# One block instead of three for attention, routing and experts, with a longer lead and whole-row scatters

## The edit

The three blocks become one. `attention` now returns a function for each engine, which `feed_forward` calls first and goes on from; what used to be a barrier is now a wait on the semaphores concerned. Buffers needed early in routing have space of their own (six tiles of x2 among them), and the others lie over attention's. The first six x2 loads and their statistics and the first norm are issued before attention ends, and the last steps of attention's way out (`finish`, `invert`, `residual`) stand between the first steps of routing. GpSimd's constants and the clearing of the lists move into attention's fourth batch. The shared expert follows nine tiles behind instead of five, and the lists are read at step 38 of 41, while the shared expert's last tiles run; experts go on in the same loops. Each tile of experts is scattered by one instruction with whole rows, which waits for the scatter two tiles back, and, by a table read into a register, for the one just before only at the first and last tile of an expert and after them. The early turns of routing alternate between two PSUM banks. The splitting of the down weights takes two chunks a step instead of one.

The diff, without the changes of indentation and of names, cut to what matters:

```diff
-LEAD = 5
-X_RING = 14
+LEAD = 9
+X_RING = 17
+X_FIRST = 6
+G_RING = X_FIRST
+Y_RING = 3
...
-D_FROM = 8
+D_FROM = 12
+LIST_STEP = B + LEAD - 3
...
 # attention, sync
-            for b in range(-1, B + 3):
+        for b in range(-1, B + 1):
+            if b == LIST_BATCH:
+                ffn["clear_lists"](sp)
+            if b == B - 1:
+                ffn["first_x2"](sp)
...
-            drain_ring(sp, x2_written, B)
+        def finish(n):
+            if n == 0:
+                load_rden(B - 2)
+                write_x2(B - 3)
+                load_den(B - 1)
+            elif n == 1:
+                write_rden(B - 1)
+                load_parts(B - 1)
+                load_rden(B - 1)
+            elif n == 2:
+                write_x2(B - 2)
+            elif n == 3:
+                write_x2(B - 1)
...
 # attention, vector and scalar
+                if i == 0 and b == B - 1:
+                    ffn["first_stats"](dve)
...
+        ffn["first_norm"](act)
+        copy_o(B - 1, 1)
...
 # feed_forward
+    def turn_at(t):
+        if t < LEAD:
+            return turn_ps[:, :] if t % 2 == 0 else down_ps[:, 1]
+        return turn_ps[:, :] if t < B or (t - B) % 2 == 0 else plan_ps[:, :]
...
 # feed_forward, sync
+        sp.wait_ge(before["pv_done"], STEPS * B)
+        for s in range(B + LEAD + 2):
+            if live(s + X_FIRST):
+                load_x2(sp, s + X_FIRST)
+            if s % 2 == 1 and s < 8:
+                finish(s // 2)
...
 # feed_forward, gpsimd
+        for m in range(X_FIRST // 2):
+            scale_rows(m)
+        shared_scales()
+        residual(B - 2)
         low_parts = iter(range(D_CHUNKS))
         for s in range(B + LEAD):
-                if s % 2 == 1 and live(s + AHEAD):
+            if s % 2 == 1 and live(s + AHEAD) and s + AHEAD > X_FIRST:
                 scale_rows((s + AHEAD) // 2)
+            if s == X_FIRST - AHEAD + 1:
+                residual(B - 1)
             g, r = divmod(s - GROUP - 2, GROUP)
             if 0 <= g < GROUPS_T and r in (0, 2):
                 list_tokens(g, r // 2)
             if s == 2 * GROUP:
                 list_pads()
...
         load_list()
...
             def add_y(i):
-                pool.wait_ge(y_done, i + 1)
-                for h in range(HALVES):
-                    if i >= 1:
-                        pool.wait_ge(y_added[h], 16 * i)
-                    nc.gpsimd.indirect_dma_start(
-                        out=half_rows,
-                        out_offset=bass.IndirectOffsetOnAxis(ap=keep["half_ids"][:, h, i:i + 1], axis=0),
-                        in_=y[:, i % 3, D // HALVES * h:D // HALVES * (h + 1)], in_offset=None,
-                        compute_op=ALU.add).then_inc(y_added[h], 16)
+            newer = None
+            if i >= 3:
+                newer = pool.value_load(keep["add_wait"][0:1, i:i + 1], min_val=16, max_val=8 * (TILES + 1))
+            if i == 0:
+                drain_ring(pool, out_written, B)
+            pool.wait_ge(y_done, i + 1)
+            if i >= 2:
+                pool.wait_ge(y_added[i % 2], 16 * (i // 2))
+            if i >= 3:
+                pool.wait_ge(y_added[(i - 1) % 2], newer)
+            elif i >= 1:
+                pool.wait_ge(y_added[(i - 1) % 2], 16)
+            G.indirect_dma_start(
+                out=out_rows, out_offset=bass.IndirectOffsetOnAxis(ap=keep["ids"][:, i:i + 1], axis=0),
+                in_=y_at(i), in_offset=None, compute_op=ALU.add).then_inc(y_added[i % 2], 16)
...
 # feed_forward, vector: the table (last is 1 for an expert's first and last tile)
+            then(V.tensor_scalar(ends[:, 1], ends[:, 0], -1.0, num_p[:, :], ALU.add, ALU.is_equal))
+            then(V.tensor_reduce(last, ends[:, 1], AX.X, ALU.max))
+            then(V.scalar_tensor_tensor(last, nth, 0.0, last, ALU.is_equal, ALU.max))
+            then(V.scalar_tensor_tensor(last, owner, float(E), last, ALU.is_equal, ALU.max))
...
+            then(V.tensor_copy(wait_f[:, :], wait_i[:, :]))
+            then(V.tensor_tensor(keep["add_wait"][:, :], wait_f[:, 0:TILES], vals_ps[:, 4], ALU.add))
...
 # feed_forward, tensor
         for s in range(B + LEAD):
             j = s - LEAD
             if live(s):
                 turn(s)
             if live(j):
                 gate_up(j)
             if live(s):
                 router(s)
+            if s == LIST_STEP:
+                turn_list()
+            if j == B - 1:
+                this = owner(0)
+                turn(B)
...
+        for i in range(TILES + 1):
+            if i < TILES:
+                gate_up_expert(i, this)
...
```

More of the change, by code:

```diff
@@ L128, in drain_ring, with attention @@
         eng.wait_ge(s, inc * len(range(k, count, len(sems))))
-def attention(nc, x, ctx_in, lengths, x2_dram, keep):
+def attention(nc, ctx, region, x, ctx_in, lengths, x2_dram, keep):
     scr = lambda name, shape, dt: nc.dram_tensor(name, shape, dt, kind="Internal").ap()
@@ new lines, in attention @@
+    turn_ps = ps("turn_ps", [P, L], F32)
+    consts = sem("consts")
+    shift_ones = sem("shift_ones")
+    len_loaded = sem("len_loaded")
+    len_ready = sem("len_ready")
+    x_loaded = [sem(f"x_loaded{k}") for k in range(2)]
+    ctx_loaded = [sem(f"ctx_loaded{k}") for k in range(CTX_RING)]
+    squared = sem("squared")
+    norm_steps = sem("norm_steps")
+    root_steps = sem("root_steps")
+    split_steps = sem("split_steps")
+    q_normed = sem("q_normed")
+    split_done = sem("split_done")
@@ new lines, in attention @@
+    split_written = [sem(f"split_written{k}") for k in range(2)]
+    stack_loaded = [sem(f"stack_loaded{s}") for s in range(SETS)]
+    nm_loaded = [sem(f"nm_loaded{s}") for s in range(SETS)]
+    v_turned = sem("v_turned")
+    v_copied = sem("v_copied")
+    smax_done = sem("smax_done")
+    max_done = sem("max_done")
+    nm_steps = sem("nm_steps")
+    nm_split_done = sem("nm_split_done")
+    nm_turned = sem("nm_turned")
+    nm_copied = sem("nm_copied")
+    st_done = sem("st_done")
+    exp_done = sem("exp_done")
@@ new lines, in attention @@
+    pv_done = sem("pv_done")
+    o_copied = sem("o_copied")
+    o_written = sem("o_written")
+    den_loaded = sem("den_loaded")
+    rden_ready = sem("rden_ready")
+    rden_written = sem("rden_written")
+    parts_loaded = [sem(f"parts_loaded{k}") for k in range(2)]
+    mixed = sem("mixed")
+    x2_ready = sem("x2_ready")
+    x2_written = [sem(f"x2_written{k}") for k in range(2)]
+    ones_ready = sem("ones_ready")
+    w_squared = sem("w_squared")
+    w_summed = sem("w_summed")
+    w_normed = sem("w_normed")
@@ new lines, in tensor, with turn_free, sums_until, turn_v @@
+    def tensor(pe, ffn):
+        pe.wait_ge(consts, 5)
+        pe.wait_ge(ident_ready, 1)
+        def turn_free(n_v, n_nm, n_w):
+            for s, n in ((v_copied, n_v), (nm_copied, n_nm), (w_normed, n_w)):
+                if n > 0:
+                    pe.wait_ge(s, n)
+        def sums_until(b):
+            return len([g for g in NORM_BATCH if g < b])
+        def turn_v(t):
+            turn_free(t, 2 * t, sums_until(t - 1))
+            pe.wait_ge(ctx_loaded[t % CTX_RING], 16 * (t // CTX_RING + 1))
+            for k in range(KT):
+                last = nc.tensor.transpose(turn_ps[:, k * P:(k + 1) * P],
+                                           ctx_sb[:, t % CTX_RING, k * P:(k + 1) * P], ident[:, :])
+            last.then_inc(v_turned, 1)
+        def turn_nm(t, s):
+            pe.wait_ge(nm_split_done, 2 * t + s + 1)
+            turn_free(t + 1, 2 * t + s, sums_until(t - 1 + s))
+            nc.tensor.matmul(turn_ps[0:4 * SHIFTS, 0:P], nm_split[:, s].rearrange("p a k c -> p (a k c)"),
+                             ident_16[:, :], start=True, stop=True).then_inc(nm_turned, 1)
+        def scores_for_max(n):
+            t, i = n // STEPS, n % STEPS
+            pair, g = i // KT, i % KT
+            if i % (STEPS // 2) == 0:
+                pe.wait_ge(stack_loaded[pair // 2], 96 * (t + 1))
+            if n - 2 >= STEPS:
+                pe.wait_ge(exp_done, n - 2 - STEPS + 1)
+            elif n >= 3:
+                pe.wait_ge(max_done, n - 2)
+            for half in range(2):
+                rows = slice(64 * half, 64 * half + STACK)
+                last = nc.tensor.matmul(score_ps[:, (2 * n) % SCORE_RING, half],
+                                        stack[rows, t % 2, 0, pair, g * P:(g + 1) * P],
+                                        stack[rows, t % 2, 1, pair, :], start=True, stop=True)
+            last.then_inc(smax_done, 1)
+        def scores(n):
+            t, i = n // STEPS, n % STEPS
+            pair, g = i // KT, i % KT
+            before = n + STEPS - 1
+            if i % (STEPS // 2) == 0:
+                pe.wait_ge(nm_loaded[pair // 2], 32 * (t + 1))
+            if before < STEPS * B:
+                pe.wait_ge(max_done, before + 1)
+            else:
+                pe.wait_ge(exp_done, n - 2)
+            for half in range(2):
```

(293 more changed lines are left out.)

2555 lines of the change are left out of this document (1133 added, 1422 removed).

## The program it belongs to

```python
def block(x, ctx, length, router_w, gate_up_w, down_w, shared_gate_w, shared_up_w, shared_down_w):
    x = x + attend(layernorm(x), ctx, ctx, length)         # (32, 128, 512)
    return x + ffn(layernorm(x))

def attend(q, k, v, k_length):                             # 8 heads of 16 x 512
    s = SCALE * log(k_length)
    attn = softmax(s * einsum('bhdq,bhdk->bhqk', qh, kh))
    return einsum('bhqk,bhdk->bhdq', attn, vh)

def ffn(x):                                                # 4096 tokens of 512
    shared = silu(x @ shared_gate_w) * (x @ shared_up_w) @ shared_down_w
    top_val, top_idx = top_k(x @ router_w, 2)              # 8 experts, 2 for each token
    probs = zeros.at[token, top_idx].set(sigmoid(top_val))
    gate, up = split(einsum('etd,edf->etf', probs.T[:, :, None] * x, gate_up_w))
    return shared + sum over e of (silu(gate) * up) @ down_w[e]
```

## The kernel as it stood

| | before |
|---|---|
| median of 3 runs | 1383.13 us |
| lowest, highest | 1381.6 us, 1387.64 us |
| the profiled execution's own time | 1388.23 us |
| its span | 1386.5 us |
| PE busy | 1208.3 us, 87% of the span |
| POOL busy | 960.7 us, 69% |
| ACT busy | 907.3 us, 65% |
| DVE busy | 896.3 us, 65% |
| granted TensorE clock, mean | 0.953 of full speed |

### One profiled run, no edit

One profiled execution on the slowest core, in us unless ns is written; L12 is line 12 of the kernel. 1 busy time (PEld: TensorE's weight loads), 2 busy tenths in 40 slices (PEclk: granted clock), 3 DMA queues, 4 the chain that ended last, 5 costly groups with the idle time before them and its releaser, 6 DMA issues. The chain is left out here.

```text
span 1386.5 us, 27025 instructions
## 1 busy us (share of the span) xinstructions
PE 1208.3 (87%) x9153; PEld 495.6 (36%) x9153; DVE 896.3 (65%) x1407; ACT 907.3 (65%) x1361; POOL 960.7 (69%) x1178
## 2 busy tenths in 40 slices
PE   2889998999999899999993598999499999999994
PEld 0222222232222223323320455555245544444542
DVE  6978898999899899999980454766323333233321
ACT  1677788999899798898884345565154545544542
POOL 6354558964998889999722365666358888888785
PEclk9999899999999999999997598999799999999998
DMA  4477655565555556556433632321246666666664
GB/s 125 138 209 238 187 153 162 145 181 141 171 157 157 163 148 188 152 164 187 134 105 111 223 87 69 89 82 47 63 75 105 105 105 102 102 104 105 102 100 65
DMA packets 140635, 181.68 MB, mean 131 GB/s; under 512 B 32166, under 2 KB 84134, under 8 KB 140504
## 3 DMA queue, kind: packets, MB, share of 16 engines
q1 hardware_dynamic: 110632, 142.26, 35.3%
q0 software_dynamic: 29872, 37.71, 16.9%
HBM read 109.11 MB, written 70.24 MB: 129 GB/s over the span
## 5 line engine op out<-in xcount | busy, mean ns | idle before, releaser
L548 DVE TENSOR_REDUCE neg_max<-score_ps 128x2 f32<-128x1024 f32 x512 | 606.9, 1213 | 68.3 <-PE score_ps L698 64.0
L615 ACT ACTIVATE probs<-score_ps 128x1024 f32<-128x1024 f32 x512 | 521.9, 1023 | 99.1 <-PE score_ps L717 92.5
L736 PE MATMUL o_ps<-probs,v_t 128*32 128x256 f32 x4096 | 334.5, 398 | 18.2 <-ACT o_sb L622 16.5
L1620 POOL DMA_INDIRECT out_dram<-e_y,half_ids_all x142 | 223.3, 1572 | 63.9 <-issue 44.2
L698 PE MATMUL score_ps<-stack 48*128 48x512 f16 x1024 | 206.3, 400 | 42.4 <-DMA stack<-split_dram 26.9
L717 PE MATMUL score_ps<-stack 50*128 50x512 f16 x1024 | 203.7, 394 | 6.8 <-DMA stack<-nm_rows 5.1
L1740 PE MATMUL e_gu_ps<-gate_up,e_xt 128*128 x852 | 198.3, 383 | 4.0 <-issue 1.5
L1669 ACT ACTIVATE e_xn<-e_x,x_shift_all,x_scale_all 128x512 f32<-128x512 f32 x71 | 57.7, 812 | 159.3 <-DMA e_x<-x_dram,ids_all 159.2
L1651 DVE TENSOR_TENSOR e_hid_t<-e_ht_ps,e_hid_t 128x256 f16<-128x256 f32 x71 | 30.1, 424 | 182.0 <-ACT e_hid_t L1690 182.0
L736 PEld LDWEIGHTS o_ps<-probs,v_t 128*32 128x32 f32 x4096 | 83.1, 109 | 161.3 <-issue 153.3
L717 PEld LDWEIGHTS score_ps<-stack 50*128 50x128 f16 x1024 | 49.2, 93 | 206.6 <-issue 113.1
(11 more groups left out here) (237 smaller groups left out, 1611.7 us busy)
## 6 DMA issues: line engine op xcount, KB each, us to landing
stack<-split_dram SPq DMA_DIRECT2D x384, 64.0 KB, 2.3
split_dram<-split_sb SPq DMA_DIRECT2D x64, 256.0 KB, 3.6
o_dram<-o_sb SPq DMA_DIRECT2D x128, 128.0 KB, 4.0
x_in<-in_x_dram SPq DMA_DIRECT2D x32, 256.0 KB, 3.9
ctx_sb<-in_ctx_dram SPq DMA_DIRECT2D x32, 256.0 KB, 4.2
gate_up<-in_L_ffn_gate_up_w_dram SPq DMA_DIRECT2D x8, 1024.0 KB, 6.6
num<-o_dram SPq DMA_DIRECT2D x32, 256.0 KB
x_again<-in_x_dram SPq DMA_DIRECT2D x32, 256.0 KB
```

The lines of the kernel that those rows point to most:

```text
L548: nc.vector.tensor_reduce(neg_max[:, t % 2, pair // 2, :, column_of:column_of + 1], score_ps[:, (2 * n) % SCORE_RING], AX.X, ALU.max, nega ...
L615: nc.scalar.activation(probs[:, n % PROBS_RING], score_ps[:, slot], ACT.Exp, scale=1.0 / SCORE_SCALE)\
L736: last = nc.tensor.matmul(o_ps[row:row + SLOT, cols], v_t[:, t % 2, g, 2 * pair + half, :], probs[:, n % PROBS_RING, half, q * L // 2:(q + ...
L1620: nc.gpsimd.indirect_dma_start(out=half_rows, out_offset=bass.IndirectOffsetOnAxis(ap=keep["half_ids"][:, h, i:i + 1], axis=0), in_=y[:, i ...
```

## On the chip

The kernel now needs 4.7% less time.

| | before | after |
|---|---|---|
| median | 1382.37 us | 1317.65 us |
| lowest, highest | 1381.56, 1387.64 us | 1315.5, 1320.95 us |
| profiled span | 1386.5 us | 1315.5 us |
| ratio, 95% interval | | 0.9526, 0.9495 to 0.9558 |
| PE busy | 1208.3 us, 87% | 1185.5 us, 90% |

The kernel became 65 us faster, 71 us by the profiled spans: the traced run of the kernel before, at 1388.23 us, was 6 us above its median. Four marks in each trace split the 71 us: PE's first turn of routing, the first weight load of the experts' gate and up products, the last one, and the end.

A forecast was written before the change was run, and what follows sets the result against it. Attention's bound was left unchanged up to 743 us; in the experts GpSimd set the pace, then PE would. Handover 21, lists 22, experts 21 and end 9 sum to 73 us, so about 1310 us, between 1284 and 1342.

The forecast's parts named there:

- its account of what set the experts' pace: Experts: GpSimd's gather and two scatters set about 5.06 us a tile; with one scatter PE becomes the bound.
- the two terms in front of the experts: Attention to routing, and the reading of the lists before the experts: savings of 21 and 22 us.
- the experts' term: Experts' tiles: 71 times 0.36 is 25 us saved, taken as 21 for waits at the experts' borders.
- the end's: After PE's last product, 17 us of draining scatters: one or two scatters are left, saving 9 us.
- PE's own pace: Experts: PE early on repeated every 4.70 us, against about 5.06 us a tile for GpSimd.
- Handover and lists: PE nearly idle from 743 to 771 us and busy 3.3 us from 985 to 1007: 21 and 22 us saved.
- the 39 us by which PE was to be ahead at once: Attention to routing: with first tiles loaded and normed ahead, PE goes on about 39 us sooner; 21 us counted net.
- the half clock: After the handover PE runs 26 us at half clock; restart at half clock also counted in the lists' 22 us.
- The longer lead: Routing: the shared expert's longer lead leaves four shared tiles, about 18 us, for later.
- The way to a slower kernel: Experts: whole-row scatters landing in turn, near 7 us a tile, some 140 us lost, near 1470 us; slower: chance 0.05.

## Looking back

### Why the prediction was right, and which of its steps were not

The prediction was 1310 us, from 1284 to 1342, and the measured median is 1317.65 us against 1382.37 before. Its direction holds, and so does its account of what set the experts' pace, but three of its four terms were mis-sized, and one had the wrong sign. That its sum of 73 us comes so near the traces' 71 is luck: the two terms in front of the experts were together 6 us too much, the experts' term 16 too little, and the end's 11 too much.

The gain has two main causes of equal size, each worth 36.7 of the 71 us between the traces. The first is the single scatter of whole rows in the experts, together with the early read of the expert's number: the stretch from their first to their last gate and up weight load fell from 358.7 to 322.0 us. GpSimd set the pace before, with a gather and two half-row scatters in 5.06 us a tile; a scatter of whole rows takes it 1.58 us, the same as one of half rows, so PE became the bound. With half-row scatters put back alone the kernel took 1354.08 us, 36 more, and the stretch was 361.7 us. The second is that PE goes on at the two passages in front of the experts, where waits of 27.9 us (attention to routing) and of 17.9 us (routing to the experts) are gone.

- Experts, 21 us forecast, 36.7 found. The step that failed is PE's own pace, taken as 4.70 us from two early tiles of the kernel before. It is 4.54 us, because PE now reads the expert's number into a register one tile ahead. With the reads put back just before the products the kernel took 1343.81 us and the stretch 344.6 us; its first tiles repeated every 4.70 us, and later ones took longer as the reads grew from 0.30 to as much as 0.88 us. So by these stretches, which the other parts of the change share, the single scatter alone, with late reads, is worth 14 us (358.7 to 344.6); early reads alone, with half-row scatters, are worth nothing (361.7 against 358.7); both together give 37 us. Two limits stood close above each other: the early reads pay only with the single scatter, and the single scatter pays in full only with the early reads.
- Handover and lists, 21 and 22 us forecast, 36.7 us found together: 28.1 us to routing's first turn, and 8.6 us from there to the experts. The 28.1 us are worth their full time: with the handover undone the kernel took 1344.66 us, 27 more, PE waited 24.8 us for routing's first norm, and routing and experts moved back as a whole. The step that failed here is the 39 us by which PE was to be ahead at once: they count more than the 28 us of waiting, and the half clock came back. PE was busy 18.31 of the 28 us from 743 to 771, and the granted clock was 0.50 from 750 to 780 us, though PE has no gap of 28 us any more. For the lists 22 us were too many: their waits of 10.5 and 7.4 us, 17.9 together, are gone, but what PE waits elsewhere in routing grew from 23.1 to 33.5 us. Of that, 9.9 us instead of 7.0 go to norms that stand behind 16 pad scatters on GpSimd, and 5.0 us, from 876 us on, are new: ACT waits 5.26 us there for GpSimd's splitting of the down weights, now two chunks a step, which stands behind four list scatters, and the next SiLU waits behind it. No run put the splitting back alone.
- The longer lead was counted as 18 us left for later. With the shared expert six tiles behind instead of nine the kernel took 1316.82 us, no difference that can be measured: 4 us of waiting move from one place to another. Five tiles, as before the change, were not tried.
- The end, 9 us saved by the forecast, 2.4 us lost by the trace. The forecast took one or two scatters to be left when PE is done, and two were (at 1300.08 and 1305.44 us, where PE's last product ends at 1296.5). The step that failed is what they cost: the last tiles, which no expert owns, all add zeros to the same rows, and the table makes each wait for the landing of the one before, 5.4 to 5.6 us apart. With rows of their own for them the kernel took 1312.35 us, and the trace's end was 15.0 us, 8.1 less. Against the 20.7 us of the kernel before that saves 5.7 of the forecast's 9 us, and the table took them away.
- The way to a slower kernel was real. With every scatter waiting for the one before, the kernel took 1408.36 us in one run, above the 1382.37 us before, at 5.76 us a tile; the forecast's near 7 us and 1470 us were too high. It didn't come, because the table asks for that wait only around an expert's borders. GpSimd's waits for landings still sum to 63.2 us in the changed kernel, but PE loses 1.7 us to waits in all of the experts (1.1 for a norm, 0.6 at the last product), with gathers five tiles ahead and three result buffers between them.

Why the table is needed at all is a rule of the Trainium skill, DMA: Bandwidth & Descriptors, section Rules for kernel authors: an accumulating DMA reads its destination and writes it later, and another write that lands in between is lost, so one waits for the earlier DMA's semaphore. No run here shows a lost sum, since every kernel keeps the wait wherever two scatters can meet in a row.

### What to carry to other kernels

Before a bound is taken away, look what stands right under it: here the engine that took over had a cost of its own, a register read between products, and taking it away paid nothing until the first bound was gone. Where scatters that add must not meet in a row, order only those that can meet; ordering all of them cost 91 us here, and ordering a few at the end that add only zeros cost 5 to 8. A longer lead that covers a wait is paid where it leaves the engine without work earlier; the two were equal here between six tiles and nine.

### What the runs showed of the hardware

GpSimd's time for an adding scatter of 128 rows did not change with their bytes: with rows of 2 KB it took 1.58 us and with rows of 1 KB 1.57 us, while a gather of 128 rows of 2 KB took 0.98 to 1.01 us. The landing does grow: 4.9 us from issue (median) for whole rows, against 3.6 to 3.9 us, and once 5.5, for the halves on the critical chain of the kernel before.

A read of a number into PE's register, used as an address by the products behind it, cost PE time where it stood just before a tile's gate and up products: 0.16 us a tile in the first tiles (4.70 against 4.54 us) and 0.32 us on average (22.6 us over 70 tiles), as the reads took longer. The same read just before the down products, and the one made a tile earlier, showed no cost. The Trainium skill, Runtime: NRT & Kernel Launch, section Instruction fetch mechanics, gives about 200 ns a register for a TENSOR_LOAD, told there of register loads that the runtime puts in. The reads here, from SBUF, appear in the trace under that name with 0.30 us at least and 0.31 us in the median, so for them the measured time stands.
